# K's first two products added up in PSUM, Q's first product between them, and K's first product added to three blocks by GpSimd

**Profiler page.** The page is one execution under the profiler, slowest core; times in us unless marked ns, Lnnn a source line. Parts: engine busy times, 40 slices in busy tenths (PEclk is TensorE's granted clock), DMA queues, the critical chain, the costliest instruction groups (busy, mean ns, idle before and its releaser), DMA issues.

```text
span 268.0 us, 3256 instructions; the slowest of 8 cores (265.6 to 268.0 us)
## 1 busy us (share of the span) xinstructions
PE 258.3 (96%) x1374; PEld 210.1 (78%) x1374; DVE 153.9 (57%) x171; ACT 95.3 (36%) x106; POOL 13.8 (5%) x20
## 2 busy tenths in 40 slices
PE   8799999999999999999999999999999999999990
PEld 6588888888888888888888878788888688688760
DVE  0455999994608749542130545277862706199882
ACT  1458035562754202215154020215043333415332
POOL 0000000000000000000000100000040000037010
PEclk9999999999999999999999999999999999999997
DMA  6899950030413440002141304001260513403725
GB/s 83 247 345 337 355 201 0 2 130 28 157 35 125 170 143 0 2 0 90 68 157 20 139 15 183 0 2 39 117 155 12 149 10 147 143 16 79 231 92 227
DMA packets 5902, 29.83 MB, mean 111 GB/s; under 512 B 768, under 2 KB 896, under 8 KB 3584
## 3 DMA queue, kind: packets, MB, share of 16 engines
q1 hardware_dynamic: 5744, 29.47, 33.9%
q10 hardware_dynamic: 144, 0.16, 0.2%
HBM read 25.43 MB, written 4.19 MB: 111 GB/s over the span
## 4 chain that ended last, share of the span: by engine, by line
PE 92%; DMA 4%; issue 1%; DVE 1%; ACT 0%; POOLq 0%; POOL 0%; SPq 0%; DVEq 0%
PE psum L311 85%; DMA x_raw<-x_t 4%; PE psum L338 3%; PE psum L357 1%; PE psum L371 1%; PE psum L379 1%; DVE v_c L619 0%; ACT rows L566 0%; ACT x_op L509 0%; DVE stats L755 0%; POOLq L52 0%; POOL rstd L938 0%; SPq L248 0%; DVE shift L772 0%; DVE var_eps L767 0%
## 5 line engine op out<-in xcount | busy, mean ns | idle before, releaser
L311 PE MATMUL psum<-x_op,w_hi 128*128 128x512 f32 x448 | 138.3, 390 | 0.9 <-ACT x_op L509 0.9
L311 PEld LDWEIGHTS psum<-x_op,w_hi 128*128 128x128 f32 x448 | 83.8, 188 | 18.7 <-ACT x_op L509 1.3
L622 DVE TENSOR_TENSOR w_lo<-w_raw,w_hi 128x2048 fp32r<-128x2048 f32 (+1 forms) x21 | 41.4, 1985 | 58.1 <-ACT w_hi L509 57.8
L311 PE MATMUL psum<-w_hi,x_op 128*128 128x512 f32 (+1 forms) x240 | 71.5, 382 | 0.0
L311 PE MATMUL psum<-x_op,w_lo 128*128 128x512 f32 x176 | 68.5, 389 | 0.0
L509 ACT ACTIVATE w_hi<-w_raw 128x2048 fp32r<-128x2048 f32 (+1 forms) x26 | 38.9, 1515 | 69.0 <-PE psum L311 40.9
L311 PEld LDWEIGHTS psum<-w_hi,x_op 128*128 128x128 f32 x240 | 44.0, 188 | 11.1 <-issue 3.1
L311 PE MATMUL psum<-w_lo,x_op 128*128 128x512 f32 (+1 forms) x120 | 45.0, 375 | 0.0
L311 PEld LDWEIGHTS psum<-x_op,w_lo 128*128 128x128 f32 x176 | 33.0, 188 | 6.9
L311 PEld LDWEIGHTS psum<-w_lo,x_op 128*128 128x128 f32 x120 | 22.6, 188 | 4.1
L509 ACT ACTIVATE v_c<-psum 128x512 f32<-128x512 f32 x16 | 9.6, 599 | 31.4 <-PE psum L311 31.4
(11 more groups left out here) (59 smaller groups left out, 149.5 us busy)
## 6 DMA issues: line engine op xcount, KB each, us to landing
w_raw<-w_q SPq DMA_DIRECT2D x5, 1024.0 KB, 5.9
w_raw<-w_v SPq DMA_DIRECT2D x5, 1024.0 KB, 5.8
w_raw<-w_k SPq DMA_DIRECT2D x4, 1024.0 KB, 16.5
x_raw<-x_t SPq DMA_DIRECT2D x2, 1024.0 KB, 19.9
rows<-x SPq DMA_DIRECT2D x8, 256.0 KB, 4.6
rows<-x SPq DMA_DIRECT2D x4, 512.0 KB, 4.6
out<-rows SPq DMA_DIRECT2D x8, 256.0 KB, 3.6
out<-rows SPq DMA_DIRECT2D x3, 512.0 KB, 3.5
```

What stands on the lines that cost most here:

```text
L311: step = nc.tensor.matmul(dst[:, cols], left, right, start=first and (wp, xp) == PASSES[0], stop=last and (wp, xp) == PASSES[-1], skip_gro ...
L622: return nc.vector.tensor_tensor(dst, a, b, ALU.subtract)
```

**Starting point.**

- time, median of 3 runs: 269.05 us (268.85 to 269.74)
- the profiled execution: 269.8 us, span 268.0 us
- TensorE busy: 258.3 us (96%) in 1374 matmuls
- VectorE, ScalarE, GpSimd busy: 153.9, 95.3, 13.8 us
- mean granted clock, all cores: 0.993 to 0.995
- chain that ended last: TensorE 92%, DMA 4%, issue 1%, VectorE 1%
- TensorE idle just before the product matmuls (line 311): 0.9 us in the whole span

**Reference program.**

```python
# x (128, 64, 1024), adj (128, 64, 64), three weights (1024, 1024)
output = jnp.einsum('bni,io->bno', feature, weight)
q = jnp.einsum('bni,io->bno', feature, wq)
k = jnp.einsum('bni,io->bno', feature, wk)
alpha = jnp.einsum('bno,bmo->bnm', q, k)
alpha = jnp.maximum(alpha, 0.0) * (graph != 0).astype(alpha.dtype)
alpha = jax.nn.softmax(alpha, axis=1)
return jnp.einsum('bnm,bmo->bno', alpha, output)
...
x = _layernorm(x + _L0_gnn_ref(x, adj, L0_gnn_weight, L0_gnn_wq, L0_gnn_wk), axis=-1)
```

**Patch.** K's P2 is computed into the same PSUM banks as P1, adding onto it, so the bank holds C11 when P2 is done, and ScalarE copies it out; before that, P1 alone is copied to a buffer of its own (`k_p1`, in a region of SBUF that Q's P2 uses later). Q's P1 runs between the two. K's P6 then starts its banks anew, so the intermediate blocks of K lack P1, and GpSimd adds `k_p1` to the copies for C12, C22 and C21, twelve additions of 128 by 512 elements. Q's first weights are loaded ahead of K's second, and split in quarters; K's second weights and the X block with them are now split whole. VectorE no longer adds K's C11. P6's low weights are now made ahead of the quarters of T2 and T3.

```diff
@@ -35,7 +35,7 @@
 HI, LO = 0, 1
 
 
-ORDER = [(K, P1), (K, P2), (Q, P1)] + [(K, k) for k in range(P6, P3 + 1)] + [(Q, k) for k in range(P2, P3 + 1)] + \
+ORDER = [(K, P1), (Q, P1), (K, P2)] + [(K, k) for k in range(P6, P3 + 1)] + [(Q, k) for k in range(P2, P3 + 1)] + \
         [(V, k) for k in range(P1, P3 + 1)]
 
 
...
@@ -102,11 +103,13 @@
         OPERAND = {P1: A11, P2: A12, P6: S2, P7: A21, P4: A22, P5: A11, P3: A12}
         LOW_AT = {**OPERAND, P2: LOW12}
 
+        k_p1 = place("k_p1", BLOCK, f32, region[k_at[LOW12]])
+
         def raw_of(w, k):
             return q_p1_raw if (w, k) == (Q, P1) else w_raw[REGION[w][OPERAND[k]]]
 
         def low_of(w, k):
-            elsewhere = {(K, P1): k_p1_lo, (Q, P1): q_p1_lo, (K, P6): k_s2_lo}
+            elsewhere = {(K, P1): k_p1_lo, (K, P2): k_p2_lo, (Q, P1): q_p1_lo, (K, P6): k_s2_lo}
             return elsewhere[w, k] if (w, k) in elsewhere else w_lo[REGION[w][LOW_AT[k]]]
 
         def place_in_order(w, k):
...
@@ -247,11 +252,9 @@
                 cs = slice(part.start, part.stop)
                 sp.dma_start(w_raw[REGION[K][A11]][:, cs, :], weights[K][0, 0, :, cs, :]).then_inc(w_first[0][g], 16)
                 sp.dma_start(x_raw11[:, cs, :], x_t[0, 0, :, cs, :]).then_inc(x_first[0][g], 16)
-            for g, part in enumerate(PARTS[P2]):
-                cs = slice(part.start, part.stop)
-                sp.dma_start(w_raw[REGION[K][A12]][:, cs, :], weights[K][1, 0, :, cs, :]).then_inc(w_first[1][g], 16)
-                sp.dma_start(x_raw21[:, cs, :], x_t[1, 0, :, cs, :]).then_inc(x_first[1][g], 16)
             load_w(Q, A11, q_p1_raw, q_p1_landed)
+            load_w(K, A12, w_raw[REGION[K][A12]], w_first[1][0])
+            sp.dma_start(x_raw21[:, :, :], x_t[1, 0]).then_inc(x_first[1][0], 16)
             load_w(K, A21, w_raw[REGION[K][A21]], w_landed[A21])
             load_w(K, A22, w_raw[REGION[K][A22]], w_landed[A22])
             sp.dma_start(x_raw22[:, :, :], x_t[1, 1]).then_inc(x22_landed, 16)
...
@@ -317,14 +320,19 @@
                     if (w, k, o) == (K, P6, 0):
 
                         pe.wait_ge(t2_lo_made, c + 1)
-                    step = passes(w, k, o, c, psum[:, bank, :], first and c == 0, c == C - 1, k != P2)
+                    if (w, k, o) == (Q, P1, 0):
+
+                        pe.wait_ge(q_p1_low, c + 1)
+                    step = passes(w, k, o, c, psum[:, bank, :], first and c == 0, c == C - 1, (w, k) != (Q, P2) and (w, k) != (V, P2))
                 step.then_inc(prod_done, 1)
 
             def operands(w, k):
 
                 if w == K and k > P6:
                     pe.wait_ge(x_lo_made, k - 2)
-                if (w, k) != (K, P1) and (w, k) != (K, P2):
+                if (w, k) == (K, P2):
+                    pe.wait_ge(x21_low, 1)
+                if (w, k) != (Q, P1):
                     pe.wait_ge(w_lo_made, place_in_order(w, k) - 1)
 
             def score_block(b, first, last):
...
@@ -410,44 +418,38 @@
             pe.wait_ge(idle_set, 1)
             for n in range(WARM):
                 nc.tensor.matmul(psum[:, 7, :2 * P], idle[:, :P], idle[:, :], start=True, stop=True)
-            pe.wait_ge(first_hi[P1], 1)
+            pe.wait_ge(first_hi, 1)
             for n in range(WARM_ON):
                 nc.tensor.matmul(psum[:, 7, :2 * P], idle[:, :P], idle[:, :], start=True, stop=True)
 
 
 
-            def first_step(k, o, c):
-                bank = chain_bank(K, o) if k == P1 else side_bank(K, o)
-                step = passes(K, k, o, c, psum[:, bank, :], c == 0, c == C - 1, True)
-                if c == C - 1:
-                    step.then_inc(prod_done, 1)
-
             for c in range(C):
                 if c == 0:
 
-                    pe.wait_ge(first_hi[P1], both_split(P1, 0))
+                    pe.wait_ge(first_hi, both_split(0))
                     for o in range(C):
                         passes(K, P1, o, 0, psum[:, chain_bank(K, o), :], True, False, True, which=PASSES[:1])
-                pe.wait_ge(first_low[P1], both_split(P1, c))
+                pe.wait_ge(first_low, both_split(c))
                 for o in range(C):
                     if c == 0:
                         passes(K, P1, o, 0, psum[:, chain_bank(K, o), :], False, False, True, which=PASSES[1:])
-                    else:
-                        first_step(P1, o, c)
-            for c in range(C // 2):
-                pe.wait_ge(first_low[P2], both_split(P2, c))
-                for o in range(C):
-                    first_step(P2, o, c)
-            pe.wait_ge(first_low[P2], 2 * C)
-            for o in range(C):
-                for c in range(C // 2, C):
-                    first_step(P2, o, c)
-
-            for w, k in ORDER[2:]:
+                        continue
+                    step = passes(K, P1, o, c, psum[:, chain_bank(K, o), :], False, c == C - 1, True)
+                    if c == C - 1:
+                        step.then_inc(prod_done, 1)
+
+            for w, k in ORDER[1:]:
                 operands(w, k)
                 for o in range(C):
-                    bank = side_bank(w, o) if k == P2 else chain_bank(w, o)
+                    bank = side_bank(w, o) if k == P2 and w > K else chain_bank(w, o)
                     if (w, k) == (Q, P1):
+
+                        pass
+                    elif (w, k) == (K, P2):
+
+                        pe.wait_ge(p1_copied, chunks(K, o))
+                    elif (w, k) == (K, P6):
 
                         pe.wait_ge(c11_ready, chunks(K, o))
                     elif (w, k) == (V, P1):
...
@@ -477,7 +479,7 @@
                         pe.wait_ge(added, attend_place(C21, 0) + 1)
                         halves_of_last(P5, True)
                     else:
-                        product(w, k, o, bank, k in (P1, P2, P5))
+                        product(w, k, o, bank, k in (P1, P5) or (w > K and k == P2) or (w, k) == (K, P6))
 
 
                     if (w, k, o) == (Q, P6, 0):
...
@@ -539,14 +542,16 @@
 
                 copy(x_op[k][:, HI, :, :], x_sum[k][:, :, :]).then_inc(x_hi_made, 1)
 
-            for k, a, xr in ((P1, A11, x_raw11), (P2, A12, x_raw21)):
-                for what, c in FIRST_SPLITS[k]:
-                    if what == "w":
-                        act.wait_ge(w_first[k][part_of(k, c)], 16)
-                        copy(w_hi[k][:, c, :], w_raw[REGION[K][a]][:, c, :]).then_inc(first_hi[k], 1)
-                    else:
-                        act.wait_ge(x_first[k][part_of(k, c)], 16)
-                        copy(x_op[k][:, HI, c, :], xr[:, c, :]).then_inc(first_hi[k], 1)
+            for what, c in FIRST_SPLITS:
+                if what == "w":
+                    act.wait_ge(w_first[0][part_of(0, c)], 16)
+                    copy(hi_of(K, P1)[:, c, :], w_raw[REGION[K][A11]][:, c, :]).then_inc(first_hi, 1)
+                else:
+                    act.wait_ge(x_first[0][part_of(0, c)], 16)
+                    copy(x_op[P1][:, HI, c, :], x_raw11[:, c, :]).then_inc(first_hi, 1)
+            act.wait_ge(q_p1_landed, 16)
+            for c in range(C):
+                copy(hi_of(Q, P1)[:, c, :], q_p1_raw[:, c, :]).then_inc(q_p1_hi, 1)
 
             def high_v(b, t):
 
...
@@ -558,7 +563,13 @@
 
                 for o in range(C):
                     act.wait_ge(prod_done, done(w, k, o))
-                    copy(result[w][b][:, o, :], psum[:, chain_bank(w, o), :]).then_inc(copied, 1)
+                    dst = k_p1 if (w, k) == (K, P1) else result[w][b]
+                    copy(dst[:, o, :], psum[:, chain_bank(w, o), :]).then_inc(copied, 1)
+
+            def copy_c11(o):
+
+                act.wait_ge(prod_done, done(K, P2, o))
+                copy(k_block[C11][:, o, :], psum[:, chain_bank(K, o), :]).then_inc(c11_ready, 1)
 
             def normalise(t):
                 act.wait_ge(shift_ready, t + 1)
...
@@ -573,8 +584,12 @@
                 if 1 <= n < len(ORDER) - 1:
                     high_w(*ORDER[n + 1])
                 if (w, k) == (Q, P1):
+                    act.wait_ge(x_first[1][0], 16)
+                    copy(x_op[P2][:, HI, :, :], x_raw21[:, :, :]).then_inc(x21_hi, 1)
+                elif (w, k) == (K, P2):
                     for c in range(C):
                         high_t2(c)
+                        copy_c11(c)
                 elif w == K and P6 <= k < P3:
                     high_x(k + 1)
                 if k == P1 and w != Q:
...
@@ -773,30 +789,28 @@
                                                ALU.mult, ALU.mult).then_inc(shift_ready, 1)
 
 
-            for k, a, xr in ((P1, A11, x_raw11), (P2, A12, x_raw21)):
-                lo = low_of(K, k)
-                for what, c in FIRST_SPLITS[k]:
-                    dve.wait_ge(first_hi[k], split_place(k, what, c))
-                    if what == "w":
-                        low(lo[:, c, :], w_raw[REGION[K][a]][:, c, :], w_hi[k][:, c, :]).then_inc(first_low[k], 1)
-                    else:
```

(60 more changed lines are left out.)

**Predicted.** TensorE's matmuls were taken to bound the kernel; their number stays, and VectorE loses four additions from PSUM but waits about 2 us more, so the sum is 0: 269.1 us, with 268.4 to 270.3 holding 8 times in 10.

**After the run.** New time over old: 1.0246, so slower.

The changed kernel took 276.39 us (median of 10 runs), the kernel before 269.79 us beside it: the ratio is 1.0246 (95% interval 1.023 to 1.0262). It is slower by about 6.6 us. The profiled execution took 276.2 us, its slowest core has a span of 274.4 us; before, 269.8 and 268.0. Three of these ten runs, two of the ten before, two of four with the additions in the old order, one of four with four additions whole and one of ten with GpSimd writing alone were lengthened by a slower state of one die; the ratios and the experiments' times leave them out, and without them the two medians here are 275.99 and 269.57 us.

The account below looks back on a forecast made before the run.

Parts of the forecast that it names:

- off the path, at some 1.3 us each: GpSimd's twelve additions of K's P1: claimed off the path, some 1.3 us each against a product of 10.9 us.
- a margin of 3.2 us: Ahead of K's P4: VectorE's work ended at 63.6 us before the change and was wanted at 66.8.
- The way to slower: GpSimd's additions and VectorE's stretch delay each other; TensorE waits 1 to 2 us, 270.5 us; slower by over 0.3%: 0.19.
- no wait that the new order could remove: TensorE from 11.96 us: 211 matmuls in 48.15 us without a wait, number kept, so next to nothing to gain.
- The operands of the reordered products: Q's first low parts to about 21 us, ahead of 22.9; K's second to about 30, ahead of 33.9.
- ScalarE copied K's first blocks: After K's first product: ScalarE can copy its blocks as they finish, to 23.5 us, instead of only at 23.06.
- VectorE's quarter steps ahead of P6: Twelve quarter steps end at about 45.7 us, as before; P6's last quarter is wanted near 46.9.

Follow-up runs that it names:

- four additions whole: Changed kernel with GpSimd's first four additions (C12 of K) whole, the other eight cut from 512 columns to 1: 272.94 us, ratio 1.0131.

**Why the prediction was wrong.**

The change puts K's first product, Q's first and K's second in this order, adds K's second onto its first in PSUM, and lets GpSimd add the first product to three blocks. The forecast was 269.1 us (268.4 to 270.3), no difference; measured were 276.39 us against 269.79.

**The main cause.** GpSimd's additions and VectorE's operations with both inputs in SBUF wait for each other, a whole instruction at a time. Beside the additions a whole-block operation of VectorE takes 3.38 us instead of 2.29, and an addition up to 3.35 us instead of 1.29. Six such operations stand in a row ahead of K's fifth product (P4). They took 19.85 us from the start of the first to the end of the last, against 13.50 before, so X's low part for P4 comes at 70.5 us and not at about 64.4, which is where it came with the additions cut to one column. TensorE stands for 4.2 us, and then runs for some 5 us at half clock, which costs 2.3 us more. That is 6.5 us, less the 0.3 us by which this core's first product began earlier than that of the slowest core before: 6.2, where the two profiled executions differ by 6.4 us and the medians by 6.6. With the additions cut to one column the kernel took 269.56 us, with all of them moved to where VectorE is idle or adds from PSUM 269.58, with GpSimd filling a block with zeros in place of each addition 269.2, and with the old order kept and only the additions put in 273.91 and 274.27.

**The step that failed** is the one that put GpSimd's additions "off the path, at some 1.3 us each" and gave VectorE "a margin of 3.2 us" ahead of P4. Both durations are those of an engine whose neighbour does not compete with it for SBUF. The margin was real (63.6 against 66.8 us), but nothing was set against it: six operations lost 6.4 us together, nearly 1.1 us for each addition that they met. An engine off the path made a second one late, and that one came last for P4.

**The row that would have told it.** The kernel before has one place where GpSimd reads SBUF beside VectorE operations with both inputs there, at 198 us (timeline):

```profile
197.37 2.29 DVE L622 TENSOR_TENSOR w_lo<-w_raw,w_hi 128x2048 fp32r<-128x2048 f32 x1 [1.32 <-ACT w_hi L509]
198.00 2.81 POOL L927 TENSOR_TENSOR attn_part<-attn,attn_part 128x512 fp32r<-128x512 f32 x1 [47.16 <-ACT attn_part L509]
199.58 3.38 DVE L619 TENSOR_TENSOR w_raw<-w_raw,w_raw 128x2048 f32<-128x2048 f32 x1
```

A GpSimd instruction of the same line and size takes 1.29 us at 234 us and 2.81 here, and the second VectorE operation 3.38: the prices of the changed kernel, before the change was made. The ends tell how: the first VectorE operation ends at 199.66 us, GpSimd's instruction at 200.81, 1.15 us later, and the second VectorE operation at 202.96, another 2.15 us later. Each ran while the other waited. The forecast took GpSimd's duration from the row at 234 us, where VectorE was adding from PSUM.

**The way to slower was named and mis-sized.** The forecast did name the mutual hold-up of GpSimd and VectorE as its strongest rival, but priced it at 1 to 2 us and 270.5 us, without a row for it, and without the clock. The measured wait was 4.2 us. The clock's share alone, 2.3 us, is more than that price: filling the gap with matmuls of zeros kept the clock at 1.0 and gave 273.70 us, and P4's thirteenth matmul began at 73.45 us instead of 75.79.

**What held.** TensorE had no wait that the new order could remove, so there was nothing to gain: the change with its additions moved out of VectorE's way takes 269.58 us, equal to before. The operands of the reordered products came in time, and K's third product (P6) began without a wait. ScalarE copied K's first blocks from 20.85 us on, as they were finished, instead of at 23.06. VectorE's quarter steps ahead of P6 ended at 46.3 us (44.87 plus 1.47) where 45.7 was worked out; this delay took 0.6 us of VectorE's margin ahead of P4, and did no harm by itself, since the run with the additions cut to one column had it too.

The page "SBUF — State Buffer" of the Trainium skill states, in its section "Who interferes with whom", that a VectorE instruction with two SBUF inputs contends with a GpSimd instruction that reads SBUF, not with one that only writes it, and that one with at most one SBUF input, outside the two-port modes, does not contend. This case's runs agree in all three: 3.38 us beside additions, 2.28 and 2.29 beside fills with zeros, and three additions from PSUM in 2.00 us beside GpSimd's. The same page of the Trainium skill, in its summary of rules for kernel authors, has the second of the two to issue fully blocked until the first is finished. The traces agree with this too: in the rows at 198 us the second instruction ends 1.15 us after the first and the third 2.15 us after the second, and additions of one column beside VectorE end 0.05 to 0.06 us after its operations. What looks like a stretched instruction reads as a wait and then a run of nearly the usual length.

**What to carry to other kernels.**

Work moved to GpSimd is not free because TensorE is the bottleneck: ask what VectorE does at that time. If an instruction of GpSimd reads SBUF and VectorE's have two inputs there, count each GpSimd instruction's own time nearly once more on VectorE (here 1.1 us for an addition of 1.29 us), and a whole VectorE operation on GpSimd, against the margin of the next operand that TensorE needs. Take durations from a row in which both engines do such work, and if they don't fit, place the work where VectorE is idle or reads PSUM: here one line did that and took the whole loss away. A long standstill of TensorE costs more than its length, and with eight cores the worst of them counts.

**What the runs showed of the hardware.**

- The two engines take turns, instruction by instruction, and gain next to nothing by overlapping. From 50.28 to 61.80 us of the changed kernel GpSimd ended four additions and VectorE three operations. In turns they would take 11.5 us: 0.48 for the rest of the operation under way, four times 1.15 and three times 2.15, as in the rows at 198 us. Measured were 11.52. At the pace that each has alone, 1.26 (5.05 over 4) and 2.20 us from start to start, the same work one after the other comes to 12.1. VectorE's fourth operation, begun at 60.57 us, ended 2.15 us after the last addition. That the wait lies at the start of each instruction is worked out from these ends; the profile shows only its start and end.
- So the price goes by the number and the own length of GpSimd's instructions. VectorE lost 1.09 us to an addition of 1.29 us and 0.84 to one of 1.04, 0.2 us less than its length each time, and nothing that shows to one of one column, which takes 0.19 us alone.
- A small read waits for the whole operation of VectorE. Two additions of one column took 3.86 us at 60.57 us and ended at 64.43, 0.05 us after VectorE's operation, while VectorE's stayed at 2.28 and 2.29 us; with VectorE idle, at 67.36 us, one took 0.19. Lengths on GpSimd are rough in the profile, but wherever such an addition waited, in this run and in the one with four additions whole, its end lies 0.05 to 0.06 us behind VectorE's.
- The clock fell on every core after the long standstill and only on some after a short one. After 4.2 us all eight cores fell (0.57 to 0.62 or 0.79 from 68 to 76 us). With the additions in the old order one core fell after 2.7 us and seven did not after 1.3 to 2.3, in one execution; in the other, five cores had the lower mean clock (0.985 to 0.987). With four additions whole, after 2.2 us on every core, one of eight fell in the profiled execution, and four and five had the lower mean in two others. With the gap filled, 1.6 us being left of the wait, none did (mean clocks 0.991 to 0.996). Two runs of the kernel before, without such a wait, also had one core at 0.985 and 0.987 and took 272.33 and 271.7 us. What decides it on a core was not tried.
